# One state scaling moved from ScalarE to VectorE, and GpSimd's order around it, in a Mamba and product-key FFN kernel

## The chip, the core and the metric

The kernel runs on one core of a Trainium2 chip. The time is the device time of one execution in microseconds (us), the median of three runs. The engines of the core are TensorE (PE in the profile, PEld for its weight loads), VectorE (DVE), ScalarE (ACT), GpSimd (POOL) and SyncE (SP, which only starts transfers). They run their own instruction streams and wait for one another through semaphores.

## The reference

The input is x, 8 sequences of 1024 tokens with 256 features, in float32. One layer is computed:

```python
# attention part: a Mamba mixer of 8 heads of 64, chunks of 128 tokens
x = x + layernorm(u + mamba(rmsnorm(u)))          # u = layernorm(x)
#   zxbcdt = u @ in_proj.T ; conv of 4 taps + silu ; dt = softplus(...)
#   Y_intra = (C B^T * decay * dt) X ; Y_inter = (C * exp(cum)) Hprev
#   Hnext = exp(cum_last) * Hprev + S
#   y = rmsnorm((Y_intra + Y_inter + D * X) * silu(z)) @ out_proj.T
# feed-forward part: a dense branch and 1024 experts chosen by product keys
x = x + layernorm(dense(h) + experts(h))          # h = layernorm(x)
#   4 heads, best 8 of 64 keys on each of two sides, best 8 of the 64 sums
#   w = silu((h . down_embed) * softmax(scores)) ; experts = sum of w * up_embed
```

## The kernel before

A group is 256 tokens, two chunks (c = 0, 1) of 128, so there are 32 groups. All weights stay in SBUF. Every engine has its own function `do_group(g, e, f, n)` in which the order of its work is written out by hand. In one pass the mixer of group g is computed, the feed-forward part of group e = g-1, the late rest of the feed-forward part of f = g-2, and the norm of n = g+1. Groups 0, 1 and 2 and the last three passes are written out, the others are one hardware loop with the same order.

What a pass does, in the order that matters here. TensorE projects the inputs in ten pairs (L1410). ScalarE starts each pair's convolution (L752), VectorE adds three taps (`mixer_conv`, L1084 and L1094) and frees the PSUM bank for a later pair. After pair 3 TensorE computes z for both chunks (`mixer_z`, L1430); z of chunk 0 waits until conv 2 is done, z of chunk 1 until conv 3. Later, for each chunk, the state's part is computed (`mixer_Yi`, L1487), scaled by `mixer_state` (L818, ScalarE, eight instructions of one head each) and put into yv. VectorE adds TensorE's other part to it (L1121) and multiplies by silu(z) (L1124); this is `mixer_gate`. TensorE then transposes the result (`mixer_yT`, L1536) and projects it.

The experts are dense. For each chunk and each of four heads h, GpSimd writes a 128x1024 tile Em (`weigh`, L594), VectorE zeroes what is under the threshold (`ffn_mask`, L1245) and multiplies by the products in PSUM (`ffn_times`, L1254), ScalarE applies silu (L899), and GpSimd adds the four heads into W (`collect`, L609). Em (c, h) has a buffer of its own. The last expert also gets a small correction: clz (128x80 for a chunk), made on VectorE (L1229), and summed on ScalarE (L893) with the scale last_a (L1237).

GpSimd's other work in a pass: square roots of the norms (`ffn_root`, L562 to L567; `mixer_root_y`, L541; `tail_root3`, L549; `tail_root4`, L575), the softplus (`mixer_dt`), and scalings of X and of the state H (`mixer_scale`, L518 and L524; `mixer_decay`, L535). In the kernel before, Em (1,0) waits for mixer_gate of chunk 1 (the argument `gate`), and Em (1,1) to (1,3) are made at the start of the next pass.

`later(g)` is true for all but the first group. TensorE's matmul of experts and of the dense branch share the bank f0.

Of the kernel before, what the change touches and what calls it, by code (L numbers as in the profile page):

```python
# [5 lines left out]
P = 128  # L6
# [9 lines left out]
HEADS = 8  # L16
# [57 lines left out]
def sandwich(nc, x, in_wT, norm_w, conv_w, conv_b, dt_bias, A_log, D_skip, gnorm_w, out_wT,  # L74
# [21 lines left out]
    with ExitStack() as ctx:  # L96
# [26 lines left out]
        ident_b = sb("ident_b", [P, P], BF16)  # L123
        mask_b = sb("mask_b", [P, 4, P], BF16)
# [145 lines left out]
        clz_done, last_done, cls_done = sig("clz_done"), sig("last_done", CH), sig("cls_done", CH)  # L270
# [64 lines left out]
        def _(pool):  # L335
# [4 lines left out]
            nc.gpsimd.memset(mask_b[:], 0.0).then_inc(own_pool, own.one())  # L340
            nc.gpsimd.memset(halo[:], 0.0).then_inc(own_pool, own.one())
# [240 lines left out]
            def weigh(e, c, *heads, gate=None):  # L582

                if gate is not None:
                    pool.wait_ge(y_done.sem, y_done.at(gate, CH - 1))
# [31 lines left out]
            def do_group(g, e, f, n):  # L617
# [5 lines left out]
                if c:  # L623
                    weigh(f, 1, 1, 2, 3)
                    collect(f, 0, 2, 3)
# [19 lines left out]
                if a:  # L645
                    mixer_scale(g, 1)
                    mixer_decay(g, 1)
                if c:
                    ffn_root(f)
                if b:  # L650
# [23 lines left out]
        def _(act):  # L674
# [134 lines left out]
            def mixer_state(g, c):  # L809

                act.wait_ge(Yi_ps.sem, Yi_ps.at(g, c))
                act.wait_ge(ecum_done.sem, ecum_done.at(g))

                if later(g):
                    act.wait_ge(yT_ps.sem, yT_ps.at(g - 1, c))
                    act.wait_ge(sq_done.sem, sq_done.at(g - 1, c))
# [67 lines left out]
            def ffn_experts(e, c, *heads):  # L884
                if 0 in heads:

                    act.wait_ge(clz_done.sem, clz_done.at(e))
                    act.wait_ge(last_done.sem, last_done.at(e, c))
# [4 lines left out]
                    nc.scalar.activation(cls[:], clz[:, c], ACT.Silu, scale=last_a[:, 0:1],  # L893
                                         accum_out=clsum[:, c:c + 1])\
# [29 lines left out]
            def do_group(g, e, f, n):  # L924
# [11 lines left out]
                if c:  # L936
                    ffn_experts(f, 0, 3)
# [57 lines left out]
                if a:  # L995
                    mixer_B(g, 0)
                    mixer_state(g, 0)
# [10 lines left out]
                if a:  # L1008
                    mixer_state(g, 1)
                    mixer_yT(g, 0)  # L1010
                if b:
# [4 lines left out]
                if c:  # L1016
                    ffn_norm(f)
                if b:
                    ffn_experts(e, 0, 2)
                    tail_keep(e)  # L1020

# [13 lines left out]
        def _(dve):  # L1035
# [66 lines left out]
            def mixer_scores(g, c):  # L1102

                for q in range(2):
# [3 lines left out]
                    if c or later(g):  # L1108
                        dve.wait_ge(Yn_ps.sem, Yn_ps.at(g, c - 1))
                    V.tensor_tensor(sL[:, 4 * q:4 * q + 4, :], pairb[q][:].rearrange("p (h t) -> p h t", h=4),  # L1110
                                    Ldec[:, 4 * q:4 * q + 4, :], ALU.mult).then_inc(sL_done.sem, 1)

# [81 lines left out]
            def ffn_choose(e):  # L1194
# [25 lines left out]
                for first, rows, n in CAND:  # L1220
# [6 lines left out]
                dve.wait_ge(rden_done.sem, rden_done.at(e))  # L1227
                dve.wait_ge(own_dve, own.n)
                V.tensor_tensor(masked, masked, bc(rden[:].rearrange("p c h -> p (c h)"), 2, NC), ALU.mult)\  # L1229
                    .then_inc(clz_done.sem, 1)  # L1230

            def ffn_last(e, c):

                dve.wait_ge(A_ps.sem, A_ps.at(e, c))
                if c or later(e):
                    dve.wait_ge(cls_done.sem, cls_done.at(e, c - 1))
                V.tensor_copy(last_a[:], fA[:, EXPERTS - 1:]).then_inc(last_done.sem, 1)  # L1237
# [532 lines left out]
```

## Time and profile before

| | us |
|---|---|
| median of 3 runs (range) | 2789.41 (2789.15 to 2789.63) |
| profiled execution, its own time | 2789.41 |
| its span, first to last instruction | 2787.7 |
| TensorE busy | 2638.3 (95%) |
| VectorE busy | 2433.3 (87%) |
| GpSimd busy | 2040.9 (73%) |
| ScalarE busy | 1851.2 (66%) |
| mean granted clock of TensorE | 0.992 of full speed |

The 1.7 us between the span and the time lie outside the instructions. A busy share is an average over a pass, and every pass of the loop repeats the same pattern, so one pass can be read closely and multiplied. In the timeline rows, `start us, us` are the start and the duration of a run of equal instructions. A number in brackets at a row's end is the time that the engine stood idle before it, and what ended that time. A VectorE or GpSimd duration that is longer in one place than for the same shape elsewhere is also a wait, one that has no brackets.

### The profile page before, as it was taken

The page shows a single profiled execution, that of the slowest core. Times are in us where ns is not written, and L with a number is a line of the kernel's source. Part 1 is how long each engine was busy: PE and PEld are TensorE (multiplying, and loading weights), DVE is VectorE, ACT ScalarE, POOL GpSimd, SP SyncE. Part 2 cuts the span into 40 slices and gives each one's busy share as a digit, 9 for nine tenths or more (in the row PEclk, how much of TensorE's full clock was granted, in tenths as well). Part 3 has the DMA queues.
Part 4 walks back from the last instruction along what each step waited for, and adds up shares of the span by engine and source line. Part 5 has one row for each costly group of instructions (what it writes and reads, how often), then busy time and mean ns, then how long its engine had stood idle before and what let it go on. Part 6 is the DMA issues. An engine that isn't in the chain of part 4 may idle for free. (4 is left out here: it accounts for less than half of the span.)

```text
span 2787.7 us, 50810 instructions
## 1 busy us (share of the span) xinstructions
PE 2638.3 (95%) x14624; PEld 2169.6 (78%) x14688; DVE 2433.3 (87%) x6214; ACT 1851.2 (66%) x4168; POOL 2040.9 (73%) x2688
## 2 busy tenths in 40 slices
PE   5899999999999999999999999999999999999985
PEld 4778877878877888877878877878877878877873
DVE  4488899988899988899888899888899888899885
ACT  4566766676766666766666766666766666666653
POOL 3377777877777877777877777877777877777866
PEclk9999999999999999999999999999999999999998
DMA  3000000000000000000000000000000000000000
GB/s 135 8 9 12 5 8 11 11 11 11 4 8 11 11 11 11 4 8 11 11 11 11 4 8 11 11 11 11 0 11 11 11 11 11 0 11 11 8 5 8
DMA packets 28183, 34.23 MB, mean 12 GB/s; under 512 B 2672, under 2 KB 27248, under 8 KB 27440
## 3 DMA queue, kind: packets, MB, share of 16 engines
q1 hardware_dynamic: 28144, 33.77, 3.8%
q8 instruction: 18, 0.29, 0.0%
q14 instruction: 21, 0.17, 0.0%
HBM read 25.37 MB, written 8.39 MB: 12 GB/s over the span
## 5 line engine op out<-in xcount | busy, mean ns | idle before, releaser
L1094 DVE SCALAR_TENSOR_TENSOR acc<-bank,cw,acc 128x253 f32<-128x253 f32 (+2 forms) x1920 | 773.7, 471 | 0.0
L1410 PE MATMUL bank<-hT,w_in 128*128 128x256 f32 x2560 | 611.8, 384 | 46.3 <-DVE acc L1094 45.6
L1410 PEld LDWEIGHTS bank<-hT,w_in 128*128 128x128 f32 x2560 | 481.5, 191 | 170.6 <-DVE acc L1094 67.7
L594 POOL TENSOR_TENSOR Em<-ee 128x1024 f32<-128x1024 f32 x256 | 559.2, 2204 | 39.3 <-DVE yv L1124 28.0
L1245 DVE SCALAR_TENSOR_TENSOR Em<-Em,p 128x1024 f32<-128x1024 f32 x256 | 473.5, 1850 | 3.0 <-POOL Em L594 3.0
L899 ACT ACTIVATE Em<-Em,rden 128x1024 f32<-128x1024 f32 x256 | 293.3, 1146 | 86.4 <-DVE Em L1254 86.3
L752 ACT ACTIVATE acc<-bank,cb,cw 128x256 f32<-128x256 f32 x640 | 325.2, 562 | 0.0
L1254 DVE TENSOR_TENSOR Em<-Em,products 128x1024 f32<-128x1024 f32 x256 | 310.7, 1214 | 5.6
L609 POOL TENSOR_TENSOR W<-W,Em 128x1024 f32<-128x1024 f32 x128 | 303.9, 2374 | 8.5 <-ACT Em L899 0.3
L1579 PE MATMUL products<-w_de,h2T 128*128 128x512 f32 x512 | 239.0, 610 | 44.2 <-DVE Em L1254 44.1
L733 ACT ACTIVATE xbcT<-acc 128x512 f32<-128x512 f32 x320 | 201.6, 630 | 80.3 <-DVE acc L1094 78.2
L1594 PE MATMUL bank<-h2T,w_up 128*128 128x256 f32 x1024 | 242.2, 379 | 1.4 <-ACT sim L869 0.7
L1628 PE MATMUL bank<-w_ue,WT 128*128 128x256 f32 x1024 | 233.3, 381 | 3.8 <-ACT WT L909 3.8
L1620 PE MATMUL bank<-w_down,hid 128*128 128x256 f32 x1024 | 231.4, 379 | 0.0
L388 POOL TENSOR_SCALAR ve<-mv 128x2 f32<-128x2 f32 x32 | 9.1, 283 | 287.1 <-DVE mv L1062 287.1
L1594 PEld LDWEIGHTS bank<-h2T,w_up 128*128 128x128 f32 x1024 | 194.3, 190 | 29.0 <-ACT sim L869 1.5
L1628 PEld LDWEIGHTS bank<-w_ue,WT 128*128 128x128 f32 x1024 | 192.1, 190 | 29.5 <-ACT WT L909 4.2
L1620 PEld LDWEIGHTS bank<-w_down,hid 128*128 128x128 f32 x1024 | 192.1, 190 | 25.9 <-issue 1.1
L743 ACT ACTIVATE halo<-bank 128x6 f32<-128x6 f32 x320 | 55.2, 173 | 235.6 <-PE bank L1410 235.5
L1579 PEld LDWEIGHTS products<-w_de,h2T 128*128 128x128 f32 x512 | 94.2, 194 | 142.8 <-issue 95.0
L1110 DVE TENSOR_TENSOR sL<-bank,Ldec 128x512 f32<-128x512 f32 x128 | 85.5, 687 | 117.5 <-PE bank L1497 114.4
L1084 DVE SCALAR_TENSOR_TENSOR acc<-bank,cw,halo_sum 128x3 f32<-128x3 f32 x640 | 109.0, 211 | 69.3 <-ACT acc L752 69.0
(193 smaller groups left out, 5543.1 us busy)
## 6 DMA issues: line engine op xcount, KB each, us to landing
x_in<-x_dram SPq DMA_DIRECT2D x32, 256.0 KB, 2.7
x_res<-x_dram SPq DMA_DIRECT2D x32, 256.0 KB, 2.7
out_dram<-f SPq DMA_DIRECT2D x32, 256.0 KB, 2.2
w_in<-in_wT_dram SPq DMA_DIRECT2D x1, 3080.0 KB, 12.6
w_up<-upT_dram SPq DMA_DIRECT2D x1, 1024.0 KB, 15.3
w_de<-down_eT_dram SPq DMA_DIRECT2D x1, 1024.0 KB, 17.3
w_down<-downT_dram SPq DMA_DIRECT2D x1, 1024.0 KB, 19.3
w_ue<-up_e_dram SPq DMA_DIRECT2D x1, 1024.0 KB, 21.3
```

Source lines behind the costliest of these rows:

```text
L594: nc.gpsimd.tensor_tensor(Em[:, k], bc(ee[:, k, 0:XD], 2, KEYS), bc(ee[:, k, XD:XD + KEYS], 1, XD), ALU.mult).then_inc(E_done.sem, 1)
L609: nc.gpsimd.tensor_tensor(W[:], flat[0] if h == 1 else W[:], flat[h], ALU.add)\
L752: last = nc.scalar.activation(acc[:, r, a], ps[:, a * TOK:(a + 1) * TOK], ACT.Identity, scale=cw[:, t, TAPS - 1:TAPS], bias=cb[:, t:t + 1])
L899: nc.scalar.activation(flat, flat, ACT.Silu, scale=rden[:, c, h:h + 1]).then_inc(Zs_done.sem, 1)
L1094: ins = V.scalar_tensor_tensor(acc[:, r, a, ahead:], ps[:, a * TOK:(a + 1) * TOK - ahead], cw[:, t, k:k + 1], acc[:, r, a, ahead:], ALU.mu ...
L1245: V.scalar_tensor_tensor(flat, flat, p8[:, k, TOP - 1:TOP], flat, ALU.is_ge, ALU.mult)\
L1254: V.tensor_tensor(flat, flat, fA[:], ALU.mult).then_inc(Z_done.sem, 1)
L1410: last = mm(ring[j % 2][:, a * TOK:(a + 1) * TOK], w_in[:, k, at:at + P], hT[:, k, :], start=k == 0, stop=k == DK - 1)
L1579: last = mm(fA[:, q * 512:(q + 1) * 512], h2T[:, k, c * P:(c + 1) * P], w_de[:, k, q * 512:(q + 1) * 512], start=k == 0, stop=k == DK - 1)
L1594: last = mm(yb[:, a * TOK:(a + 1) * TOK], w_up[:, k, (2 * j + a) * P:(2 * j + a + 1) * P], h2T[:, k, :], start=k == 0, stop=k == DK - 1)
L1620: last = mm(f0[:, c * D:(c + 1) * D], hid[:, i, c * P:(c + 1) * P], w_down[:, i, :], start=c == 0 and i == 0, stop=False)
L1628: last = mm(f0[:, c * D:(c + 1) * D], WT[:, 4 * q + i, :], w_ue[:, 4 * q + i, :], start=False, stop=c == CH - 1 and q == 1 and i == 3)
```

## The change

What it does, by engine:

- `mixer_state` moves from ScalarE (eight activations of 128x64 a chunk) to VectorE (one tensor_tensor of 128x512 a chunk), between `ffn_choose` and `mixer_scores` for chunk 0, and between the mask and the product of Em (0,1) for chunk 1.
- VectorE's mask of Em (0,2) now stands ahead of `mixer_gate` of chunk 1, and the product of Em (0,3) ahead of `tail_sum`.
- The correction clz is scaled by rden and last_a in `ffn_last`, once for each chunk (a scalar_tensor_tensor of 128x80), instead of once for both chunks in `ffn_choose`.
- GpSimd makes Em (1,0) and (1,1) without waiting for the gate, and Em (1,2) and (1,3) at the end of the pass instead of at the start of the next. `ffn_root` stands ahead of the decay of H.
- ScalarE's silu of Em (0,3) moves from the start of the next pass to the end of this one, and its `ffn_norm` ahead of the silu of Em (0,1).
- TensorE clears bank f0 with one bf16 matmul of 128x512 ahead of `ffn_down`.

```diff
             def weigh(e, c, *heads, gate=None):
-                if gate is not None:
-                    pool.wait_ge(y_done.sem, y_done.at(gate, CH - 1))
...
@@ GpSimd, do_group
-                    weigh(f, 1, 1, 2, 3)
                     collect(f, 0, 2, 3)
...
                     mixer_scale(g, 1)
+                if c:
+                    ffn_root(f)
+                if a:
                     mixer_decay(g, 1)
-                if c:
-                    ffn_root(f)
-                if b:
-                    weigh(e, 1, 0, gate=g)
+                if b:
+                    weigh(e, 1, 0, 1)
                 if a:
                     mixer_root_y(g)
+                if b:
+                    collect(e, 0, 1)
+                if a:
                     tail_root3(g)
                 if b:
-                    collect(e, 0, 1)
+                    weigh(e, 1, 2, 3)
@@ ScalarE
-            def mixer_state(g, c):
...
-                for h in range(HEADS):
-                    last = nc.scalar.activation(yv[:, c, h * HD:(h + 1) * HD], ring[1 - c][:, h * HD:(h + 1) * HD],
-                                                ACT.Identity, scale=ecum[:, 0, c, h:h + 1])
-                last.then_inc(Yi_read.sem, 1)
@@ VectorE
+            def mixer_state(g, c):
...
+                V.tensor_tensor(heads3(yv[:, c]), heads3(ring[1 - c][:]), bc(ecum[:, 0, c, :], 2, HD), ALU.mult)\
+                    .then_inc(Yi_read.sem, 1)
@@ ffn_last
+                V.tensor_copy(last_a[:], fA[:, EXPERTS - 1:]).then_inc(own_dve, own.one())
                 dve.wait_ge(own_dve, own.n)
+                V.scalar_tensor_tensor(clz[:, c], clz[:, c], last_a[:, 0:1], bc(rden[:, c], 2, NC),
+                                       ALU.mult, ALU.mult).then_inc(clz_done.sem, 1)
@@ VectorE, do_group
                 if b:
                     ffn_mask(e, 0, 1)
+                if a:
+                    mixer_state(g, 1)
                 if b:
                     ffn_times(e, 0, 1)
+                    ffn_mask(e, 0, 2)
                 if a:
                     mixer_gate(g, 1)
                     mixer_step(g, 1)
                 if b:
-                    ffn_mask(e, 0, 2)
                     ffn_times(e, 0, 2)
                 if c:
                     ffn_store(f)
                 if b:
                     ffn_mask(e, 0, 3)
+                    ffn_times(e, 0, 3)
                 if a:
                     tail_sum(g)
-                if b:
-                    ffn_times(e, 0, 3)
@@ TensorE, ffn_down
+                    mm(f0[:], zero_b[:], mask_b[:].rearrange("p h t -> p (h t)"), start=True, stop=False)
                 for i in range(FT):
                     last = mm(f0[:, c * D:(c + 1) * D], hid[:, i, c * P:(c + 1) * P], w_down[:, i, :],
-                              start=c == 0 and i == 0, stop=False)
+                              start=False, stop=False)
```

How the instructions stand. First VectorE around the gate of chunk 1, in the loop; first the kernel before (sL is the scores times the decay; Em from p8 is a mask, Em from products a product, yv the gate, H the step of the state):

```order
L1110 TENSOR_TENSOR sL<-bank3,Ldec 128x512
L1244 REGISTER_ALU
L1245 SCALAR_TENSOR_TENSOR Em<-Em,p8 128x1024
L1254 TENSOR_TENSOR Em<-Em,products 128x1024
L1119 REGISTER_ALU
L1121 TENSOR_TENSOR yv<-yv,bank4 128x512
L1124 TENSOR_TENSOR yv<-yv,zs 128x512
L1116 TENSOR_TENSOR H<-H,bank1 128x512
```

The same place of VectorE in the changed kernel:

```order
L1095 TENSOR_TENSOR sL<-bank3,Ldec 128x512
L1237 REGISTER_ALU
L1238 SCALAR_TENSOR_TENSOR Em<-Em,p8 128x1024
L1100 REGISTER_ALU
L1105 TENSOR_TENSOR yv<-bank0,ecum 128x512
L1247 TENSOR_TENSOR Em<-Em,products 128x1024
L1237 REGISTER_ALU
L1238 SCALAR_TENSOR_TENSOR Em<-Em,p8 128x1024
L1116 TENSOR_TENSOR yv<-yv,bank4 128x512
L1119 TENSOR_TENSOR yv<-yv,zs 128x512
L1111 TENSOR_TENSOR H<-H,bank1 128x512
```

Two instructions now stand ahead of the gate that did not: the state's scaling and a mask.

GpSimd from the scaling of chunk 1 on, in the kernel before (Xw is the end of mixer_scale, H the decay, vf to shiftf are ffn_root, vey and rsy mixer_root_y):

```order
L524 TENSOR_TENSOR Xw<-Xdt,ecum 128x512
L535 TENSOR_TENSOR H<-H,ecum 128x512
L562 TENSOR_SCALAR vf<-mvf 128x2
L563 TENSOR_SCALAR negf<-mvf 128x2
L565 TENSOR_TENSOR rsf<-vf,half_neg 128x2
L567 TENSOR_TENSOR shiftf<-negf,rsf 128x2
L594 TENSOR_TENSOR Em<-ee 128x1024
L541 TENSOR_SCALAR vey<-ssq 128x2
L544 TENSOR_TENSOR rsy<-vey,half_neg 128x2
```

The same place of GpSimd in the changed kernel:

```order
L526 TENSOR_TENSOR Xw<-Xdt,ecum 128x512
L564 TENSOR_SCALAR vf<-mvf 128x2
L565 TENSOR_SCALAR negf<-mvf 128x2
L567 TENSOR_TENSOR rsf<-vf,half_neg 128x2
L569 TENSOR_TENSOR shiftf<-negf,rsf 128x2
L537 TENSOR_TENSOR H<-H,ecum 128x512
L594 TENSOR_TENSOR Em<-ee 128x1024 x2
L543 TENSOR_SCALAR vey<-ssq 128x2
L546 TENSOR_TENSOR rsy<-vey,half_neg 128x2
```

The decay of H moved behind the four small instructions, and two Em follow it where one did.

VectorE after conv 1 of the next pass, in the changed kernel (in the kernel before the row with clz isn't there):

```order
L1079 SCALAR_TENSOR_TENSOR acc<-bank1,cw,acc 128x255 x2
L1225 ISA
L1227 COPY last_a<-products 128x1
L1229 SCALAR_TENSOR_TENSOR clz<-clz,last_a,rden 128x80
L1237 ISA
L1238 SCALAR_TENSOR_TENSOR Em<-Em,p8 128x1024
L1063 REGISTER_ALU
L1069 SCALAR_TENSOR_TENSOR acc<-bank0,cw,halo_sum 128x3 x2
```

One small instruction with two inputs in SBUF has come between the copy and the mask of Em (1,0).

## Rows read from the trace of the kernel before

**Rows 1.** The page's first part: busy time, share, instructions of each engine.

```profile
PE 2638.3 (95%) x14624; PEld 2169.6 (78%) x14688; DVE 2433.3 (87%) x6214; ACT 1851.2 (66%) x4168; POOL 2040.9 (73%) x2688
```

**Rows 2.** Waits: who waited for whom, us in total, times, longest.

```profile
PE products L1579 <- DVE Em L1254: 44.1, 31, 18.2
```

**Rows 3.** Timeline of PE over one pass: start us, us, engine, line, operation.

```profile
1269.78 3.70 PE L1579 MATMUL products<-w_de,h2T 128*128 128x512 f32 x8 [0.72 <-DVE Em L1254]
...
1284.12 3.60 PE L1430 MATMUL bank<-w_in,hT 128*128 128x512 f32 x8
...
1297.66 1.99 PE L1410 MATMUL bank<-hT,w_in 128*128 128x256 f32 x8 [0.47 <-DVE acc L1094]
...
1311.42 1.99 PE L1410 MATMUL bank<-hT,w_in 128*128 128x256 f32 x8 [0.73 <-DVE acc L1094]
...
1344.59 0.61 PE L1536 MATMUL bank<-ident,yv 128*128 128x128 f32 x4
...
1353.62 3.70 PE L1579 MATMUL products<-w_de,h2T 128*128 128x512 f32 x8 [0.72 <-DVE Em L1254]
```

**Rows 4.** Timeline of DVE from the gate of chunk 0 to conv 1.

```profile
1333.30 0.69 DVE L1121 TENSOR_TENSOR yv<-yv,bank 128x512 f32<-128x512 f32 x1 [1.41 <-PE bank L1527]
1334.02 2.04 DVE L1124 TENSOR_TENSOR yv<-yv,zs 128x512 f32<-128x512 f32 x1
...
1339.83 1.27 DVE L1245 SCALAR_TENSOR_TENSOR Em<-Em,p 128x1024 f32<-128x1024 f32 x1
1341.14 1.22 DVE L1254 TENSOR_TENSOR Em<-Em,products 128x1024 f32<-128x1024 f32 x1
...
1343.79 0.69 DVE L1124 TENSOR_TENSOR yv<-yv,zs 128x512 f32<-128x512 f32 x1
...
1350.52 0.87 DVE L1135 SCALAR_TENSOR_TENSOR v<-bank,rsy,u 128x256 f32<-128x256 f32 x2
...
1353.48 0.34 DVE L1084 SCALAR_TENSOR_TENSOR acc<-bank,cw,halo_sum 128x3 f32<-128x3 f32 x2
...
1356.07 1.27 DVE L1155 SCALAR_TENSOR_TENSOR x<-v,rs,x_res 128x256 f32<-128x256 f32 x2
...
1358.33 0.35 DVE L1084 SCALAR_TENSOR_TENSOR acc<-bank,cw,halo_sum 128x3 f32<-128x3 f32 x2
```

**Rows 5.** Timeline of POOL in the same stretch and behind it.

```profile
1342.09 0.22 POOL L562 TENSOR_SCALAR vf<-mvf 128x2 f32<-128x2 f32 x1
...
1343.48 0.20 POOL L567 TENSOR_TENSOR shiftf<-negf,rsf 128x2 f32<-128x2 f32 x1
...
1354.30 2.36 POOL L609 TENSOR_TENSOR W<-Em 128x1024 f32<-128x1024 f32 x1
...
1360.25 6.61 POOL L594 TENSOR_TENSOR Em<-ee 128x1024 f32<-128x1024 f32 x3
1366.82 4.79 POOL L609 TENSOR_TENSOR W<-W,Em 128x1024 f32<-128x1024 f32 x2
```

**Rows 6.** Timelines of POOL and of DVE, 1303 to 1308 us, where they meet.

```profile
1303.60 2.35 POOL L609 TENSOR_TENSOR W<-W,Em 128x1024 f32<-128x1024 f32 x1
1306.03 2.36 POOL L609 TENSOR_TENSOR W<-W,Em 128x1024 f32<-128x1024 f32 x1
1305.42 0.61 DVE L1180 TENSOR_TENSOR ee<-sim,s 128x64 f32<-128x64 f32 x1
1305.96 2.48 DVE L1184 TENSOR_TENSOR ee<-s 128x32 f32<-128x32 f32 x2
```

**Rows 7.** Four lines over the run: duration ns min/median/max, first and last start.

```profile
L1110 DVE TENSOR_TENSOR sL<-bank,Ldec x128: 678/691/693, 80.3 to 2679.9; 128x512 f32<-128x512 f32 x128
L594 POOL TENSOR_TENSOR Em<-ee x256: 1894/1904/2891, 156.3 to 2753.9; 128x1024 f32<-128x1024 f32 x128
L535 POOL TENSOR_TENSOR H<-H,ecum x64: 1038/1045/1953, 77.9 to 2680.9; 128x512 f32<-128x512 f32 x64
L1449 PE MATMUL bank<-mask_b,ident_b x64: 379/379/390, 66.8 to 2670.8; 128*128 128x512 bf16 x64
```

More of the change, by code:

```diff
@@ L123, in sandwich @@
         ident_b = sb("ident_b", [P, P], BF16)
+        zero_b = sb("zero_b", [P, P], BF16)
         mask_b = sb("mask_b", [P, 4, P], BF16)
@@ L340, in _ @@
             nc.gpsimd.memset(mask_b[:], 0.0).then_inc(own_pool, own.one())
+            nc.gpsimd.memset(zero_b[:], 0.0).then_inc(own_pool, own.one())
             nc.gpsimd.memset(halo[:], 0.0).then_inc(own_pool, own.one())
@@ L580, in tail_root4, with weigh @@
                 nc.gpsimd.tensor_tensor(shift4[:], rs4[:], neg_mean4[:], ALU.mult).then_inc(root4.sem, 1)
-            def weigh(e, c, *heads, gate=None):
-                if gate is not None:
-                    pool.wait_ge(y_done.sem, y_done.at(gate, CH - 1))
+            def weigh(e, c, *heads):
                 for h in heads:
@@ L892, in ffn_experts @@
                         act.wait_ge(W_done.sem, W_done.at(e - 1, c))
-                    nc.scalar.activation(cls[:], clz[:, c], ACT.Silu, scale=last_a[:, 0:1],
-                                         accum_out=clsum[:, c:c + 1])\
+                    nc.scalar.activation(cls[:], clz[:, c], ACT.Silu, accum_out=clsum[:, c:c + 1])\
                         .then_inc(cls_done.sem, 1)
@@ L1008, in do_group @@
                 if a:
-                    mixer_state(g, 1)
                     mixer_yT(g, 0)
+                if c:
+                    ffn_norm(f)
                 if b:
@@ L1020, in do_group @@
                     tail_keep(e)
+                    ffn_experts(e, 0, 3)
             mixer_norm(0, None)
@@ L1111, in mixer_scores @@
                                     Ldec[:, 4 * q:4 * q + 4, :], ALU.mult).then_inc(sL_done.sem, 1)
+            def mixer_state(g, c):
+                dve.wait_ge(Yi_ps.sem, Yi_ps.at(g, c))
+                if later(g):
+                    dve.wait_ge(yT_ps.sem, yT_ps.at(g - 1, c))
+                    dve.wait_ge(sq_done.sem, sq_done.at(g - 1, c))
+                V.tensor_tensor(heads3(yv[:, c]), heads3(ring[1 - c][:]), bc(ecum[:, 0, c, :], 2, HD), ALU.mult)\
+                    .then_inc(Yi_read.sem, 1)
             def mixer_step(g, c):
@@ L1226, in ffn_choose @@
                 V.reciprocal(rden[:].rearrange("p c h -> p (c h)"), den[:]).then_inc(rden_done.sem, 1)
[L1227 to L1230, printed above, removed]
             def ffn_last(e, c):
                 dve.wait_ge(A_ps.sem, A_ps.at(e, c))
-                if c or later(e):
-                    dve.wait_ge(cls_done.sem, cls_done.at(e, c - 1))
-                V.tensor_copy(last_a[:], fA[:, EXPERTS - 1:]).then_inc(last_done.sem, 1)
+                dve.wait_ge(rden_done.sem, rden_done.at(e))
+                V.tensor_copy(last_a[:], fA[:, EXPERTS - 1:]).then_inc(own_dve, own.one())
+                dve.wait_ge(own_dve, own.n)
+                V.scalar_tensor_tensor(clz[:, c], clz[:, c], last_a[:, 0:1], bc(rden[:, c], 2, NC),
+                                       ALU.mult, ALU.mult).then_inc(clz_done.sem, 1)
             def ffn_mask(e, c, *heads):
@@ L1301, in do_group @@
                 if a:
+                    mixer_state(g, 0)
                     mixer_scores(g, 0)
```

16 lines of the change are left out of this document (3 added, 13 removed).

## The prediction

> **What bounds the kernel now.** I read the shares first. TensorE is busy 95% of the span, VectorE 87%, GpSimd 73%, ScalarE 66% [rows 1], so TensorE sets the pace unless something makes it stand. Next I took one pass of TensorE's timeline. The products start at 1269.78 and again at 1353.62, so a pass takes 83.84 us, and it holds three waits for VectorE: 0.72 us for the last product of Em (0,3) (31 times in the run [rows 2]; the longest of these is in the last passes), and 0.47 and 0.73 us for convolutions [rows 3]. They make 1.92 us; all that TensorE can still gain is about that, 2.3% of a pass.
>
> Then I looked at what TensorE only just does not wait for. The gate of chunk 1 on VectorE ends at 1343.79 + 0.69 = 1344.48, and the transpose that needs it starts at 1344.59 [rows 3, 4], with no idle time. Whatever the change puts ahead of that gate is paid in full.
>
> Last I looked for hidden waits, durations that are too long. The multiplication of the gate takes 0.69 us in chunk 1 and 2.04 in chunk 0 [rows 4]; the decay of H takes 1.04 us, but up to 1.95 [rows 7]; the two small subtractions L1184 take 2.48 us while GpSimd adds into W [rows 6]. 
> **The change, part by part.** I walk one pass, starting where VectorE waits for TensorE (1333.30, 1.41 us idle [rows 4]), since this point stands still relative to TensorE. Up to the mask of Em (0,1) at 1339.83 nothing large changes. The state scaling of chunk 0 (0.69 like sL [rows 7]) falls into VectorE's idle time ahead of sL, and ScalarE's relief of 16 activations lies beside TensorE's work; both cost and gain nothing. The new small clz instruction meets GpSimd's decay and Em; I allow 0.1 us.
>
> The gate of chunk 1. The mask (0,1) ends at 1341.10. An instruction that doesn't need the one before starts 0.07 us before its end (1305.42 + 0.61 against 1305.96 [rows 6]). So the state scaling takes until 1341.71, the product (0,1), 1.22 us, until 1342.86, and the moved mask (0,2) is due at 1342.78. GpSimd meanwhile: its small vf is held until 1341.15, the four small instructions of ffn_root last 1.37 us from the end of the first to the end of the last (1342.31 to 1343.68 [rows 5]), so H is due at 1342.5, ahead of the mask by 0.25. It keeps the port for its 1.04 us. The mask runs 1343.4 to 1344.7, the add of the gate starts at 1344.6, its multiplication is due 0.72 later (as 1333.30 to 1334.02), at 1345.3. But Em (1,0), which no longer waits for the gate, took the port at 1344.55 for 1.90 us [rows 7]. The multiplication runs 1346.3 to 1347.0, with the 0.1 above 1347.1 instead of 1344.48. TensorE stands 2.6 us there.
>
> The end of the pass. From 1347.02: step of H 0.61, product (0,2) 1.14, store 0.61, mask (0,3) 0.1 of waiting and 1.27, product (0,3) 1.18: tail_sum starts at 1351.9 (before 1350.52). Its product now lies ahead of it, so conv 0 starts 1.85 later, at 1353.75 (1353.48 less 1350.52, less 1.11 for the product that stood between them, = 1.85 [rows 4]), and the residual L1155 is due 2.59 later, 1356.34. GpSimd's next large instruction came 3.78 after tail_sum's start (1354.30 [rows 5]), so at 1355.7; it now is Em (1,2). The two residual instructions and Em (1,2), (1,3) take turns: Em to 1357.6, residual to 1357.9, Em to 1359.6, residual to 1360.0 (before, 1356.07 + 1.27 = 1357.34). Conv 1 followed 0.99 after that end: now 1360.95 (before 1358.33).
>
> The start of the next pass. Conv 1 takes 2.59, the copy 0.2, so clz is due at 1363.7. GpSimd's root of the residual was over 1.92 after conv 1's start (1360.25 [rows 5]): at 1362.9 it starts what used to be Em (1,1) and now is W += Em (0,2), and then (0,3), 4.79 for the two. Clz is held until 1365.1. Its own time I put at 0.23, between 0.18 for 32 elements (half of the tail of L1184, where nobody interfered) and 1.27 for 1024 by the straight line. Then the mask (1,0) is due at 1365.25 and the second W at 1365.3. In [rows 6] just this happened: L1180 was held by one W, L1184 was due at 1305.96, the second W at 1306.03, and the W went first. I take it that it does here: the mask runs 1367.5 to 1368.8, conv 2 and conv 3 follow (2.59 each and 0.08), conv 3 ends at 1373.96. TensorE's z of chunk 1 needs it: 1374.05. It would have been due at 1284.12 + 1.72 + 83.84 = 1369.68 in the old rhythm.
>
> From there on TensorE has no waits: after the masks (1,1) to (1,3), which GpSimd no longer disturbs (W is done), conv 4 ends at 1385.0 and its pair is due at 1385.4. So the old waits of 0.47 and 0.73 go, and the one for product (0,3) too.
>
> The sum for a pass: from 1333.30 to z of chunk 1 1374.05 - 1333.30 = 40.75; from z of chunk 1 to the next such point 1333.30 - 1285.84 = 47.46, less 0.47 and 0.73, = 46.26. Together 87.01, against 83.84: +3.17 us. Passes with both g and f are 30 (g = 2 to 31): +95 us. The profiled execution was 2789.41 with a span of 2787.7; its time is the median of the runs, so the forecast is 2789.4 + 95 = 2884 us.
>
> The clearing matmul lies on TensorE where it waits for z anyway. Where TensorE is the bound it costs between 0.2 and 0.38 (the row of L1449 says 0.38 [rows 7], and such rows overlap); I take 0.22. ScalarE's moves change nothing: it does silu of (0,3) after its product either way, and W (0,3) starts long after. At the end of the run W (0,2) and (0,3) stand ahead of the mask (1,0) as before; I count nothing.
>
> The Trainium skill (SBUF — State Buffer, Who interferes with whom) describes the port as an exclusive lock that the one who issues first gets for the whole instruction, and names two SBUF inputs on VectorE as a case that contends with GpSimd. By that rule the mask (1,0), due 0.05 before the second W, would go first; that is the second case below. The trace differs in the one like case that it has: 1305.96 lost to 1306.03 [rows 6].
>
> The Trainium skill (Perfetto Trace Analysis, Optimizing Scalar/DVE Operations) advises to offload from VectorE to ScalarE where VectorE is saturated; this change goes the other way, at shares of 87% and 66% [rows 1].
>
> **The rivals.** (1) The mask (1,0) wins against W (0,3). Then it ends at 1366.5, conv 3 at 1371.7, and z does not wait. TensorE then pays 2.6 at the gate and 0.22 for the clearing, less 1.92: +0.9 us a pass, +28 us, 2817 us. For it: the margin is 0.05 us on estimated times. Against it: rows 6.
>
> (2) Faster. H and Em don't get in ahead of the mask (0,2) and the gate: if the mask, due 0.25 after H, comes first, it ends at 1344.05, the multiplication at 1345.5, TensorE stands 1.1 instead of 2.6, and if z doesn't wait either, the pass is 1.1 + 0.22 - 1.92 = -0.6 us, 30 times -18: 2771 us. It decides at a gate later by less than 1.70 us. With no holding at all the gate is 0.9 late, -0.8 a pass, 2765 us. For it: the three known waits do vanish. Against it: the decay's path from the same release is shorter by 0.25.
>
> (3) VectorE falls behind further: the masks (1,1) to (1,3) and the two best-key searches also meet GpSimd, and the convolution waits stay (1.2 us a pass more): +4.4, 2920 us.
>
> That the change has no effect on time asks that 2.6 and 1.92 cancel, an accident.
>
> **How the numbers follow.** The forecast 0.52, rival (1) 0.23, rival (2) 0.15, rival (3) 0.05, something between -0.2% and +0.2% 0.05. A measurement of this kernel can't tell less than about 0.2% (6 us) from no change. The forecast's own range is 2865 to 2905, 0.5 us a pass either way. To leave out no more than 2 in 10, the range goes down past case (1): 2802 to 2905. Faster 0.15, same 0.04, slower 0.81.
>
> **What would show it.** The state scaling near 0.69 us each and never held. TensorE's transpose L1536 of chunk 1 with about 2.6 us idle ahead of it, released by VectorE's gate; the multiplication in chunk 1 near 1.7 us instead of 0.69. No idle time ahead of the products. The residual pair lasting 3.6 instead of 1.27 us, the mask (1,0) over 3 us, and z of chunks 0 and 1 waiting for VectorE some 2 us together. If z does not wait, it is case (1). If the gate's multiplication takes 0.7 us, it is case (2), and the whole forecast is wrong.

## The result

The changed kernel takes 2840.82 us (2839.64 to 2842.14, 4 runs) where the kernel before, run beside it, takes 2789.52 (2789.15 to 2792.82, 4 runs): a ratio of 1.0181, interval 1.0164 to 1.0199. It is slower by 51 us. The forecast was 2884, in a range of 2802 to 2905. The direction and the range hold, but the sum was not right in its steps: one of its two large terms isn't there, and a term that it doesn't have is. The range holds only because it had been widened downwards for rival (1); the forecast's own, 2865 to 2905, does not hold.

Line numbers below are those of the changed kernel. The page's first part after, to be held against [rows 1]:

```profile
PE 2684.0 (95%) x14720; PEld 2215.7 (78%) x14720; DVE 2449.3 (86%) x6310; ACT 1737.2 (61%) x3656; POOL 2100.9 (74%) x2689
```

TensorE is busy for 46 us more. The clearing matmuls, 0.38 us each in the rows, make 12 of them; some other work has become longer. The mean granted clock went from 0.992 to 0.972 of full speed. Where they lie shows in the groups of instructions by line, in the output projection (columns: busy us, mean ns of one, idle time before them); first the kernel before, then the changed one:

```profile
L1546 PE MATMUL bank<-w_out,yT 128*128 128x256 f32 x512 | 115.8, 379 | 0.0
```

```profile
L1541 PE MATMUL bank<-w_out,yT 128*128 128x256 f32 x512 | 151.4, 462 | 0.0
```

The same 512 matmuls take 35.6 us more. Now the waits of the changed kernel (us in total, times, longest), the answer to [rows 2]:

```profile
PE bank L1531 <- DVE yv L1119: 65.6, 31, 2.5
PE products L1574 <- DVE Em L1247: 17.7, 1, 17.7
PE bank L1405 <- DVE acc L1079: 10.8, 8, 2.2
```

The wait for the last product of Em (0,3) is gone but for one at the run's end, and those for convolutions fell from 45.6 us in 68 to 10.8 in 8. In their place the transpose of chunk 1 waits for VectorE's gate. TensorE's timeline of a pass, the answer to [rows 3]:

```profile
1365.91 1.95 PE L1501 MATMUL bank<-Xw,Btok 128*128 128x64 f32 x16
1369.98 1.12 PE L1531 MATMUL bank<-ident,yv 128*128 128x128 f32 x4 [2.13 <-DVE yv L1119]
1370.89 4.76 PE L1541 MATMUL bank<-w_out,yT 128*128 128x256 f32 x16
1375.49 3.62 PE L1405 MATMUL bank<-hT,w_in 128*128 128x256 f32 x16
...
1379.76 3.68 PE L1574 MATMUL products<-w_de,h2T 128*128 128x512 f32 x8
...
1385.00 0.38 PE L1614 MATMUL bank<-mask_b,zero_b 128*128 128x512 bf16 x1
1385.22 3.62 PE L1616 MATMUL bank<-w_down,hid 128*128 128x256 f32 x16
...
1394.29 3.60 PE L1425 MATMUL bank<-w_in,hT 128*128 128x512 f32 x8
```

See first the 2.13 us of idle time, then what follows it: four transposes in 1.12 us (0.61 in [rows 3]) and 16 output matmuls in 4.76, for which 3.62 is the time when the clock is full, as the next row of 16 has it. No idle time stands before the products, and none before z (L1425, 1394.29), where the forecast had over two microseconds. TensorE's clock by stretch (columns: us of PE busy and matmuls, granted clock, DMA):

```profile
1366.00:1370.00 4.00, 1.87 (x18) 0.97 0.00 0
1370.00:1376.00 6.00, 6.00 (x23) 0.73 0.13 44
1376.00:1382.00 6.00, 6.00 (x29) 1.00 0.00 0
```

The clock has two levels, 1.2 and 2.4 GHz; 0.73 of full speed is a mean of the two. It fell while TensorE stood for the gate or just after, and came back by 1376.

VectorE at the gate, the answer to [rows 4]:

```profile
1362.82 1.27 DVE L1238 SCALAR_TENSOR_TENSOR Em<-Em,p 128x1024 f32<-128x1024 f32 x1
1364.01 0.68 DVE L1105 TENSOR_TENSOR yv<-bank,ecum 128x512 f32<-128x512 f32 x1
1364.61 1.21 DVE L1247 TENSOR_TENSOR Em<-Em,products 128x1024 f32<-128x1024 f32 x1
1365.74 1.88 DVE L1238 SCALAR_TENSOR_TENSOR Em<-Em,p 128x1024 f32<-128x1024 f32 x1
1367.55 0.68 DVE L1116 TENSOR_TENSOR yv<-yv,bank 128x512 f32<-128x512 f32 x1
1368.25 1.67 DVE L1119 TENSOR_TENSOR yv<-yv,zs 128x512 f32<-128x512 f32 x1
```

and GpSimd beside it, the answer to [rows 5]:

```profile
1365.50 1.04 POOL L537 TENSOR_TENSOR H<-H,ecum 128x512 f32<-128x512 f32 x1
1366.50 5.19 POOL L594 TENSOR_TENSOR Em<-ee 128x1024 f32<-128x1024 f32 x2
```

H holds the mask (0,2) (1.88 instead of 1.27), Em (1,0) holds the gate's multiplication (1.67 instead of 0.69), as forecast.

**The pass, added up.** From start to start of the output matmuls a pass now takes 85.33 us, against 83.83: +1.50. Its parts, each as a difference of starts between the two traces:

| part | us a pass |
|---|---|
| gate: from L1501 to the transpose 4.07 us (1365.91 to 1369.98), before 1.79 | +2.28 |
| clock: transposes to output matmuls 0.91 for 0.44, output matmuls 4.76 for 3.62 | +1.61 |
| clearing matmul, 1385.00 to 1385.22 | +0.22 |
| old waits gone: 0.87, 0.63 and 0.89 from start to start, and 0.2 for slower matmuls right behind them | -2.6 |
| sum | +1.5 |

Times 30 that is 45 us. The other 5.4 lie between the outputs of groups 0 and 1 (80.04 us instead of 74.62). They come with a fall of the clock in group 1 that can't be put down to the change (last section).

### The profile page after: what moved, and what is told of

It reads as the page before. It is cut to its first block and busy times, and to the rows that moved or that the text cites. A ratio compares the mean times of both kernels' runs of the same rounds, so it can differ in the third digit from the quotient of the medians.

```text
span 2838.7 us, 50280 instructions
## 1 busy us (share of the span) xinstructions
PE 2684.0 (95%) x14720; PEld 2215.7 (78%) x14720; DVE 2449.3 (86%) x6310; ACT 1737.2 (61%) x3656; POOL 2100.9 (74%) x2689
## 5 line engine op out<-in xcount | busy, mean ns | idle before, releaser
L1405 PE MATMUL bank<-hT,w_in 128*128 128x256 f32 x2560 | 606.3, 382 | 11.4 <-DVE acc L1079 10.8
L594 POOL TENSOR_TENSOR Em<-ee 128x1024 f32<-128x1024 f32 x256 | 578.8, 2280 | 11.3 <-issue 11.3
L1238 DVE SCALAR_TENSOR_TENSOR Em<-Em,p 128x1024 f32<-128x1024 f32 x256 | 407.1, 1590 | 0.0
L609 POOL TENSOR_TENSOR W<-W,Em 128x1024 f32<-128x1024 f32 x128 | 337.0, 2633 | 8.5 <-ACT Em L887 0.3
L1616 PEld LDWEIGHTS bank<-w_down,hid 128*128 128x128 f32 x1024 | 193.7, 192 | 28.9 <-issue 0.7
L609 POOL TENSOR_TENSOR W<-Em 128x1024 f32<-128x1024 f32 x64 | 152.2, 2378 | 13.8 <-PE bank L1604 9.2
```

The lines of the kernel that those rows point to most:

```text
L594: nc.gpsimd.tensor_tensor(Em[:, k], bc(ee[:, k, 0:XD], 2, KEYS), bc(ee[:, k, XD:XD + KEYS], 1, XD), ALU.mult).then_inc(E_done.sem, 1)
L609: nc.gpsimd.tensor_tensor(W[:], flat[0] if h == 1 else W[:], flat[h], ALU.add)\
L1238: V.scalar_tensor_tensor(flat, flat, p8[:, k, TOP - 1:TOP], flat, ALU.is_ge, ALU.mult)\
L1405: last = mm(ring[j % 2][:, a * TOK:(a + 1) * TOK], w_in[:, k, at:at + P], hT[:, k, :], start=k == 0, stop=k == DK - 1)
L1616: last = mm(f0[:, c * D:(c + 1) * D], hid[:, i, c * P:(c + 1) * P], w_down[:, i, :], start=False, stop=False)
```

## The experiments

Each kernel's time is compared with the kernel before, run in turns with it on the same chip. E1 to E4 start from the changed kernel.

**E1 (e1_fill): TensorE's idle time filled.** Nine matmuls whose result nobody reads, in the gap at the gate:

```diff
                     mixer_S(g, 1)
+                    if b:
+                        pe.wait_ge(Yi_read.sem, Yi_read.at(g, 1))
+                        for _ in range(9):
+                            mm(ring[0][:], zero_b[:], mask_b[:].rearrange("p h t -> p (h t)"), start=True, stop=True)
                     mixer_yT(g, 1)
```

> The changed kernel, with nine matmuls whose result nobody uses (bf16, 128x512, into a bank that is free there) on TensorE between mixer_S and mixer_yT of chunk 1, where it stands idle 2.1 us for VectorE's gate. Theory A: of the 1.5 us by which a pass is longer, 1.6 come from TensorE's clock, which falls after that idle time (the granted clock is 0.73 from 1370 to 1376, the 16 output matmuls take 4.77 instead of 3.62 us). Then the output matmuls go back to 3.62, and the run takes about 29 x 1.6 = 46 us less, 2795. Rival B: the slower matmuls have another cause (the transfers that land there, or what the other engines do), and the filler changes nothing or delays the transpose: 2840 to 2850.

Measured: 2795.82 us, ratio 1.0016 (1.0007 to 1.0026). Work was added and 45 us went. The gate comes when it came:

```profile
1344.93 1.95 PE L1501 MATMUL bank<-Xw,Btok 128*128 128x64 f32 x16
1346.93 1.89 PE L1706 MATMUL bank<-mask_b,zero_b 128*128 128x512 bf16 x8
1349.02 0.65 PE L1531 MATMUL bank<-ident,yv 128*128 128x128 f32 x4 [0.19 <-DVE yv L1119]
1349.51 3.62 PE L1541 MATMUL bank<-w_out,yT 128*128 128x256 f32 x16
```

From L1501 to the transpose 4.09 us, as in the changed kernel, but the output matmuls are back at 3.62, and the mean clock at 0.991. So 45 of the 51 us are the cost of the clock behind the gate. With the clock held there, a pass takes 83.85 us against 83.83, since the gate's 2.28 and the 0.22 nearly cancel against the 2.6 of the old waits. The 6 us that are left are almost all in group 1: from output to output E1 takes 79.82 us there (95.81 to 175.63), for 74.62 in the kernel before.

**E2 (e2_gate): Em (1,0) waits for the gate again.** In GpSimd's order, ahead of `weigh(e, 1, 0, 1)`:

```diff
                 if b:
+                    if a:
+                        pool.wait_ge(y_done.sem, y_done.at(g, CH - 1))
                     weigh(e, 1, 0, 1)
```

> The changed kernel, but GpSimd waits for the gate of chunk 1 before Em (1,0), as in the kernel before. Theory A (the port is held by Em, and the clock follows the idle time): the multiplication of the gate goes from 1.67 to 0.69 us, TensorE's idle time from 2.1 to 1.1, and as group 1 kept its clock after 1.67 us idle, the output matmuls take 3.62 again: 1.0 + 1.6 = 2.6 us a pass, 29 x 2.6 = 75 us less, 2766. Rival C (only the length of VectorE's work ahead of the gate counts, and the clock stays low after any idle time there): 1.0 us a pass or less, 2812 or more.

Measured: 2819.3 us, ratio 1.0098 (1.0082 to 1.0115). The gate did what was expected (multiplication 0.69, idle time 1.14). The time is far from the theory's 2766; it lies in rival C's "2812 or more", but not for rival C's reason, since the clock holds in most passes. GpSimd is later by what it waits, and its Em now lies on VectorE's store (0.89 us for 0.68), mask (0,3) (2.92 for 1.27) and residual pair (2.90), so conv 1 and conv 3 come late. The waits:

```profile
PE bank L1533 <- DVE yv L1121: 33.7, 30, 1.1
PE bank L1407 <- DVE acc L1081: 26.7, 28, 2.4
PE bank L1427 <- DVE acc L1081: 13.8, 24, 1.4
```

So most of what was won at the gate is lost again at pair 3 and at z (0.82 and 0.51 us of idle time in one pass). This also covers the clock: in 11 of the 29 passes it falls behind the gate (last section), and a pass takes 84.70 us with it or without it. Three passes with two falls among them (1105.10 to 1359.19) take 254.09 us, 84.70 each. What the slow matmuls take, TensorE waits less afterwards.

**E3 (e3_mask): the mask (0,2) behind the gate again.**

```diff
                     ffn_times(e, 0, 1)
-                    ffn_mask(e, 0, 2)
                 if a:
                     mixer_gate(g, 1)
                     mixer_step(g, 1)
                 if b:
+                    ffn_mask(e, 0, 2)
                     ffn_times(e, 0, 2)
```

> The changed kernel, but the mask of Em (0,2) stands behind the step of H again, as in the kernel before. It takes 1.88 us ahead of the gate (0.6 of it held by the decay of H). Theory A: the multiplication is then due at 1366.46, about when Em (1,0) is due (1366.50); if Em goes first the gate is only 0.9 us earlier (idle 1.2 us, full clock: 2.5 us a pass, 2768), if the multiplication goes first 2 us or more (2740 to 2750). Rival C (work alone): 1.27 us a pass, 2804.

Measured: 2891.4 us, ratio 1.0357 (1.034 to 1.0375). Both theories miss by 80 us or more, though at the gate the idle time is 1.14 us, as theory A had it (1.2). VectorE in one pass:

```profile
1302.29 2.04 DVE L1119 TENSOR_TENSOR yv<-yv,zs 128x512 f32<-128x512 f32 x1
1304.86 2.32 DVE L1238 SCALAR_TENSOR_TENSOR Em<-Em,p 128x1024 f32<-128x1024 f32 x1
1308.35 2.54 DVE L1261 TENSOR_TENSOR f<-f,x_late 128x512 f32<-128x512 f32 x1
```

The three instructions want 0.69, 1.27 and 0.68 us and take 6.9: one by one each meets a large one of GpSimd. TensorE then waits at the products, at pairs 2 and 3 and at z, and a pass takes 87.06 us. So mask (0,2) ahead of the gate, which looks like a delay of the gate, is the better place: in the changed kernel the decay of H holds it for 0.6 us, and Em (1,0) the multiplication for 1.0, where here the three together are held for 4.3.

**E4 (e4_state): the state scaling on ScalarE again.** Function and places are those of the kernel before, all else as changed; for chunk 1, for example:

```diff
@@ ScalarE, do_group
+                    mixer_state(g, 1)
                     mixer_yT(g, 0)
@@ VectorE, do_group
-                if a:
-                    mixer_state(g, 1)
                 if b:
                     ffn_times(e, 0, 1)
```

> The changed kernel, but mixer_state on ScalarE again, at its two places of before; all else changed. Theory A: without the 0.6 us of the scaling the mask (0,2) is due at 1365.14, ahead of the decay of H (1365.50), goes first, and the gate ends near 1367.9 instead of 1369.9: idle 0.1, full clock, 3.6 us a pass, about 2740. Rival C (work alone, 0.6 us a pass, clock still low): 2823.

Measured: 2793.59 us, ratio 1.0014 (1.0005 to 1.0024). Idle time at the gate 0.35, output matmuls 3.62, so the clock is kept. As the theory said, the mask (0,2) now goes ahead of the decay of H and is not held (1.28 us), and the multiplication takes 0.97. But the 2740 of the theory needed the old waits to stay away, and pair 3 now waits 0.66 and z 0.51: VectorE, not held up by TensorE at the gate any more, shows its own length from the gate to conv 3.

**E5 (e5_times): the product (0,3) ahead of `tail_sum`, in the kernel before.**

```diff
                     ffn_mask(e, 0, 3)
+                    ffn_times(e, 0, 3)
                 if a:
                     tail_sum(g)
-                if b:
-                    ffn_times(e, 0, 3)
```

> The kernel before with one part of the change: VectorE's product (0,3) ahead of tail_sum. Theory A (the wait ends and costs nothing elsewhere): the 0.87 us from start to start go, 2763 us. Theory C (VectorE's port moves the cost): tail_sum ends 1.1 later, so GpSimd's root of it and its first W too, the W then lies on the residual pair, which lasts 2.9 instead of 1.27, conv 1 ends 1.6 later and pair 3 waits for it: most of the gain is given back, 2783 to 2792 us.

Measured: 2828.67 us, ratio 1.0137 (1.012 to 1.0154), outside both expectations. The wait at the products is gone, and those for convolutions rose to 92.1 us in 98 from 45.6 in 68. VectorE:

```profile
1369.76 1.22 DVE L1254 TENSOR_TENSOR Em<-Em,products 128x1024 f32<-128x1024 f32 x1
1370.90 0.87 DVE L1135 SCALAR_TENSOR_TENSOR v<-bank,rsy,u 128x256 f32<-128x256 f32 x2
...
1373.32 0.35 DVE L1084 SCALAR_TENSOR_TENSOR acc<-bank,cw,halo_sum 128x3 f32<-128x3 f32 x2 [0.48 <-issue]
...
1375.92 1.80 DVE L1155 SCALAR_TENSOR_TENSOR x<-v,rs,x_res 128x256 f32<-128x256 f32 x2
```

In the kernel before the product stood in front of conv 0 and filled the time until conv 0 could start; now VectorE stands there 0.48, and GpSimd's W holds the residual pair (1.80 for 1.27 in [rows 4]). With 0.25 of small gaps besides, conv 1 starts 14.56 us after the output matmuls (1364.16 to 1378.72) for 13.30 before (1345.03 to 1358.33). That is 1.26 us on VectorE's way from the gate to the convolutions for which TensorE waits, and a pass became 1.26 longer (85.09). The wait at the products was no part of that way, so its end gives nothing while the way stays or grows. The part of the change that takes away the wait is by itself a loss.

**E6 (e6_zero): the clearing matmul in the kernel before.**

```diff
+                    mm(f0[:], zero_b[:], mask_b[:].rearrange("p h t -> p (h t)"), start=True, stop=False)
                 for i in range(FT):
                     last = mm(f0[:, c * D:(c + 1) * D], hid[:, i, c * P:(c + 1) * P], w_down[:, i, :],
-                              start=c == 0 and i == 0, stop=False)
+                              start=False, stop=False)
```

> The kernel before with one part of the change: the clearing matmul of f0 ahead of ffn_down. The forecast put it at 0.22 us a pass where TensorE is the bound: +7 us, 2796 us. Rival: the matmul only fills time that TensorE then waits less for the next conv (0.47 and 0.73): 2790 us.

Measured: 2790.01 us, ratio 0.9999 (0.9989 to 1.0008): the rival. TensorE waits behind it anyway; its waits for convolutions fell from 45.6 us to 39.3. In the changed kernel, without those waits, it moved the next start by its 0.22.

**E7 (e7_turn): who goes first, the mask (1,0) or the second W.** One small copy on VectorE between the scaling of clz and the mask, in the changed kernel:

```diff
                     ffn_last(f, 1)
+                    V.tensor_copy(spare[:], ones[:]).then_inc(own_dve, own.one())
                     ffn_mask(f, 1, 0)
```

> The changed kernel, with a copy of 128x128 (ones to a spare tile, some 0.1 to 0.2 us) on VectorE between the scaling of clz of chunk 1 and the mask of Em (1,0). In the changed kernel that mask was issued at 1389.25 and GpSimd's second W at about 1389.31, and the mask went first. Theory D: whoever issues first gets the port, and 0.06 us decided the step of the forecast that missed. With the copy the second W goes first, the mask lasts about 3.4 us instead of 1.27, conv 2 and conv 3 end 2.2 later, z of chunk 0 waits 1.2 and z of chunk 1 0.8 more, the two W last 4.8 instead of 5.9: 2.0 us a pass, about 2901 us. Rival E: the mask goes first for another reason (its size, its engine), or z has more slack than the rows say: W x2 stays at 5.9, z does not wait, 2841 to 2846 us.

Measured: 2940.2 us, ratio 1.0538 (1.052 to 1.0555). First this place in the changed kernel, in the timeline of VectorE:

```profile
1387.69 1.64 DVE L1229 SCALAR_TENSOR_TENSOR clz<-clz,last_a,rden 128x80 f32<-128x80 f32 x1
1389.25 1.27 DVE L1238 SCALAR_TENSOR_TENSOR Em<-Em,p 128x1024 f32<-128x1024 f32 x1
```

and the second W on GpSimd:

```profile
1389.31 3.44 POOL L609 TENSOR_TENSOR W<-W,Em 128x1024 f32<-128x1024 f32 x1
```

The same in E7, VectorE:

```profile
1432.45 1.64 DVE L1230 SCALAR_TENSOR_TENSOR clz<-clz,last_a,rden 128x80 f32<-128x80 f32 x1
1434.02 0.21 DVE L1278 COPY spare<-ones 128x128 f32<-128x128 f32 x1
1434.15 3.38 DVE L1239 SCALAR_TENSOR_TENSOR Em<-Em,p 128x1024 f32<-128x1024 f32 x1
```

and the second W on GpSimd:

```profile
1434.07 2.38 POOL L610 TENSOR_TENSOR W<-W,Em 128x1024 f32<-128x1024 f32 x1
```

In the changed kernel the second W comes 0.06 us after the mask; the mask goes first and W is held (3.44 us for 2.38). In E7 it comes 0.08 ahead of the mask, and the mask is held for 2.1. TensorE then:

```profile
1413.45 1.12 PE L1533 MATMUL bank<-ident,yv 128*128 128x128 f32 x4 [2.14 <-DVE yv L1120]
1414.36 6.05 PE L1543 MATMUL bank<-w_out,yT 128*128 128x256 f32 x16
...
1440.18 1.98 PE L1427 MATMUL bank<-w_in,hT 128*128 128x512 f32 x4 [0.97 <-DVE acc L1080]
1442.77 1.98 PE L1427 MATMUL bank<-w_in,hT 128*128 128x512 f32 x4 [0.61 <-DVE acc L1080]
```

A copy that puts the mask off by 0.13 us costs 99 us. A pass takes 88.75 us for 85.33: 2.0 at z (z's two halves start 2.59 apart, not 1.72, and the first 1.1 later), as expected, and 1.29 that was not, since the output matmuls take 6.05 for 4.76. The other 0.1 was not traced.

**E11 (e11_both): E7 with E1's nine matmuls in the gap.**

> e7_turn (the copy ahead of the mask of Em (1,0), 2940 us) with the nine unused matmuls of e1_fill in TensorE's idle time at the gate. In e7_turn the output matmuls take 6.05 us instead of 3.62, in the changed kernel 4.76. Theory D+A: z's waits cost 2.0 us a pass whatever the clock is, and the rest of e7_turn's loss (6.05 - 4.76 = 1.29 a pass, 39 us) is the clock that falls after the idle time at the gate; with the gap filled both clock terms go: 2796 + 30 x 2.0 = 2856 us. Rival F: z's waits lower the clock by themselves, or more than 2.0 us a pass is lost at z: 2880 us or more.

Measured: 2862.79 us, ratio 1.0259 (1.0242 to 1.0276). The output matmuls take 3.62 again and 77 us go, though z still waits (1.16 and 0.61). Against E1 the held mask costs 67.0 us, 2.23 a pass. The expectation was 2.0; its direction and size stand.

**E8 (e8_conv): the rest of VectorE's chain.** E4, with conv 2 and conv 3 ahead of clz and the mask (1,0):

```diff
-                conv(1)
+                conv(1, 2, 3)
                 if c:
                     ffn_last(f, 1)
                     ffn_mask(f, 1, 0)
-                conv(2, 3)
-                if c:
                     ffn_times(f, 1, 0)
```

> The changed kernel with the state scaling back on ScalarE (as e4_state, 2794 us) and, on VectorE, conv 2 and conv 3 ahead of last_a, clz and the mask of Em (1,0), so that these come when both W are done. Theory A+C: what is left in e4_state is VectorE's chain from the gate to conv 3: pair 3 waits 0.66 for conv 1, z 0.51 for conv 3. The new order takes away z's wait and the 1.4 us for which clz is held; pair 3's wait stays: 0.5 to 0.7 us a pass, 2773 to 2779 us. Rival: conv 3 then waits for ScalarE's part of pair 3 and the masks behind it come late for the products, nothing is won: 2790 us or more.

Measured: 2775.74 us, ratio 0.9948 (0.9932 to 0.9965), as expected: clz takes 0.30 for 1.63, z does not wait, pair 3 waits 0.67.

**E9 (e9_late): Em (1,2) and (1,3) where they were**, in E8. On GpSimd:

```diff
                 if c:
+                    weigh(f, 1, 2, 3)
                     collect(f, 0, 2, 3)
...
                     tail_root3(g)
-                if b:
-                    weigh(e, 1, 2, 3)
```

> e8_conv (2776 us) with GpSimd's Em (1,2) and (1,3) made at the start of the next pass, behind the root of the residual's norm, instead of ahead of the residual pair. Theory: the residual pair, 2.90 us in e8_conv since it takes turns with these two Em, goes back to 1.27, conv 1 ends 1.6 earlier and pair 3's wait of 0.67 (0.8 from start to start) ends: 24 us, 2752 us. Rival: the two Em and behind them the two W come 3.8 later, lie on clz and the masks (1,0) and (1,1), and conv 4 comes late for its pair as in e5_times: 2776 us or more.

Measured: 2756.0 us, ratio 0.9879 (0.9862 to 0.9895), as expected. The residual pair, which took 2.90 us in E8, takes 0.87 at 1339.28, and pair 3 starts at 1345.08 without a wait; a pass takes 82.61 us.

**E10 (e10_nozero): E9 without the clearing matmul**, the diff of E6 the other way round.

> e9_late without the clearing matmul. If e9_late leaves TensorE no wait behind it, the 0.22 us a pass are won in full: 7 us less than e9_late, 2745 us. If a wait for VectorE follows, nothing is won, as in e6_zero.

Measured: 2752.09 us (2750.47 to 2756.95), ratio 0.986 (0.9844 to 0.9877). E9 had 2751.55 to 2758.34, so the two can't be told apart, and a pass takes 82.61 us in both: a later pair waits 0.56 here and 0.35 in E9, which gives the 0.22 back, as in E6. Both are faster than both kernels of the case, by 1.2 to 1.4% against the kernel before. They keep the change's order at the gate and its product (0,3), and leave out its move of the state.

**E12 (e12_state_on): the state scaling on VectorE, in E9**, the diff of E4 the other way round.

> The changed kernel (state scaling on VectorE) with the order of e9_late: conv 2 and conv 3 ahead of clz and the mask of Em (1,0), and GpSimd's Em (1,2) and (1,3) at the start of the next pass. It differs from e9_late (2756 us) by the state scaling alone, as the changed kernel (2841) from e4_state (2794), where that was worth 47 us. Theory A+C: there the scaling took away waits of pair 3 and z (0.66 and 0.51), which paid for part of it; here only 0.35 is left to take, so it costs more: the gate's idle time goes from 0.34 to 2.1 and the output matmuls from 3.62 to 4.7, 3.3 us a pass less 0.4, some 2840 us. Rival: the scaling costs what it did, 47 us, 2803 us. Rival 2: without the two Em ahead of the residual pair the whole pass lies otherwise, Em (1,0) doesn't hold the gate's multiplication, and it costs under 30 us.

Measured: 2838.94 us, ratio 1.0176 (1.0158 to 1.0195), as expected. TensorE waits 2.15 us at the gate in every pass, and the output matmuls then take 4.53. So the scaling on VectorE costs 47 us in the order of the change (2841 against E4's 2794), where it also takes away waits, and 83 in the order of E9, where hardly any are left to take.

## The prediction, step by step

*The state scaling near 0.69 us and never held:* right; 0.68 to 0.69 in all 64.

*The gate of chunk 1, TensorE idle for 2.6 us:* right in mechanism (H first, then the mask, then Em (1,0) ahead of the multiplication). Measured 2.13 in brackets, 2.28 from start to start. The multiplication took 1.67 as said, and the mask (0,2) 1.88 for 1.9. The 0.3 us too much is a sum of small ones. From the start of the mask (0,1) to the gate's end it took 7.10 us (1362.82 to 1369.92); the forecast had 7.19, and 0.1 for clz on top. The mask (0,1) itself also starts 0.12 earlier against TensorE: 3.09 us ahead of L1501, for 2.97 ahead of the same matmuls before. E4 and E12 show from both sides that the scaling puts it there.

*The old waits, 1.92, vanish:* they do, and are worth 2.6. The bracket leaves out what lies between an idle time and the starts around it, 0.15 us at each, and the slower matmuls behind it. Mis-sized by 0.7 us, 20 us in the run. The moved product takes away the first of them by itself, as the forecast had it, but in E5 the other two grow by more than that. That those vanish as well is the scaling's doing: with it on VectorE the waits for convolutions are 10.8 us in the changed kernel and 9.9 in E12, without it 28.9 in E4 and 20.3 in E9.

*The residual pair 3.6 us:* 2.52. It became due just as the first of the two Em ended (1381.40; the Em start at 1379.57), so it was held by one Em and not by the better part of two. The moved part stands: before it was 1.27 [rows 4], and E9, which takes the two Em away, has 0.87.

*Clz held, then the mask (1,0) loses to the second W, z waits 2.2 us:* this step failed. Clz was held (1.64), the mask won. The step was read off [rows 6], and that reading was wrong. The row says `x2`, starts at 1305.96 and lasts 2.48; I took 1305.96 as the issue of the instruction that was held. The line over that stretch (ns min, median, max, then first and last start) says otherwise:

```profile
L1184 DVE TENSOR_TENSOR ee<-s x2: 179/1277/2375, 1306.0 to 1306.1; 128x32 f32<-128x32 f32 x2
```

Two instructions: one of 179 ns at 1306.0, ahead of W at 1306.03 and not held, and one at 1306.1, behind W, held to 2375 ns. So the precedent agrees with rival (1), not with the forecast. The Trainium skill (SBUF — State Buffer, Who interferes with whom) says that issue order decides who blocks, not the shape of the operation; by that rule the prediction named rival (1). All three places agree with it, [rows 6], the changed kernel and E7, at margins of 0.03 to 0.08 us. Rival (1) had this step right, at 2817 us, though not the clock.

What that step would have cost is as forecast: with W first (E7 and E11) z costs 2.0 and 2.23 us a pass, for a forecast of 2.2.

*The clearing matmul 0.22:* right here, and nothing in the kernel before (E6). ScalarE's moves and the split of clz, put at nothing or 0.1 us, were not run by themselves; the sum of a pass closes without them.

*What isn't in the forecast: the clock.* No term has it. The prediction took TensorE's idle time as costing its own length, and the trace of before had nothing against it: 0.47 to 0.73 us stood ahead of matmuls at full speed. Here the idle time of 2.13 costs 1.61 more behind it. E1 gives 45 us for it.

From 2884: z not waiting takes 66 (2.2 times 30), the old waits 20 and the gate 10; the clock adds 48. That gives 2836, 5 short of the measured 2841; these are the 5.4 of group 1. The forecast missed by 43, since the errors partly cancelled; had W gone first, the time would have been near E7's 2940, outside the range. That the range holds is in part luck for this reason. It also left out more than the "2 in 10" that it names: rival (2), rival (3) and no change add up to 0.25.

## What to carry to other kernels

Where two engines share a port, a plan of one's order is right only together with the other's: E3 and E5 each undo or do one sensible thing and lose 50 and 39 us to instructions that then meet elsewhere, and E2 wins 21 where 75 were expected. At margins under 0.1 us put the order beyond doubt (E8 moves the mask past both W) instead of forecasting who wins, and don't take a row that groups several instructions for the one that you mean. And a stall of TensorE can be priced twice, by its length and by the clock behind it. It was here, and it was not in E2, where TensorE waits again later in the pass. So try a handful of unused matmuls in it before anything else: in E1 nine of them told in one run what the stall was and what the clock.

## What was not expected of the hardware

The length of an idle time alone doesn't tell whether the clock falls. In E2 every pass has the same wait at the gate, and some passes run on at full clock and some don't:

```profile
1274.00 0.89 PE L1533 MATMUL bank<-ident,yv 128*128 128x128 f32 x4 [1.14 <-DVE yv L1121]
1274.68 5.12 PE L1543 MATMUL bank<-w_out,yT 128*128 128x256 f32 x16
...
1358.70 0.66 PE L1533 MATMUL bank<-ident,yv 128*128 128x128 f32 x4 [1.14 <-DVE yv L1121]
1359.19 3.62 PE L1543 MATMUL bank<-w_out,yT 128*128 128x256 f32 x16
```

In the first group TensorE has the same two waits in both kernels of the case, 2.21 and 0.31 us. TensorE's timeline in the kernel before, and the clock of the stretch behind:

```profile
150.65 0.63 PE L1474 MATMUL bank<-ident,xbcT 128*128 128x128 f32 x4 [2.21 <-ACT Ldec L782]
```

```profile
152.00:156.00 4.00, 4.00 (x39) 1.00 0.01 4
```

and of the changed kernel:

```profile
150.20 0.63 PE L1469 MATMUL bank<-ident,xbcT 128*128 128x128 f32 x4 [2.21 <-ACT Ldec L785]
```

```profile
152.00:156.00 4.00, 4.00 (x21) 0.50 0.02 4
```

Full clock in one, 0.50 (1.2 GHz) in the other, 21 matmuls where there were 39. The waits are equal to 0.01 us, and end 0.45 us apart. It is not the change that decides. E6, in the order of the kernel before, has the same wait of 2.21 us, and its clock falls too:

```profile
152.00:156.00 4.00, 4.00 (x20) 0.50 0.00 2
```

It takes 77.85 us between its first two outputs, for 74.62. E7, in the order of the changed kernel, keeps its clock there and takes 74.53, without the 1.67 us that TensorE otherwise waits at the gate of group 1. So the 5.4 us of this group can't be charged to the change. What decides is not settled here; in the steady passes of the changed kernel and of E12 it fell every time behind 2.1 us, in E2 in 11 of the 29 passes behind 1.14, in E4 in none behind 0.35 but in the last pass behind 2.28, and how far the output matmuls are slowed (4.53, 4.76, 6.05) differs behind nearly the same idle time. The Trainium skill (TensorE: Matmul & The Clock Gate, A second HAM failure mode: psum-queue depth-cycling) tells of short idle times between groups of matmuls that make the clock swing between its two levels. These traces show such swings, with 4.76 us for 3.62 behind a single idle time of 2.13 in each pass; 18 of the 29 passes of E2 show none behind 1.14.

Two effects of the port on small instructions were not expected either: GpSimd's vf of 128x2 takes 1.16 us for 0.23 where it meets a mask, and the clz of 80 elements takes 1.64 for 0.30 (E8) where it meets W.
